# Two attentions on eight cores: a ring of three banks without the second transposition, and weighted sums paired over two column groups

### What does this kernel compute?

```python
# first attention, 16 heads, 256 tokens
scores = einsum('bhid,bhjd->bhij', q, k) * scale
kerple = -p * log1p(a * |i - j|)
combined = concat([scores over heads, kerple over heads], -1)      # 32 wide, at each (i, j)
hdn = gelu(combined @ w1 + b1, approximate=False)
refined = hdn @ w2 + b2
scores = scores + kerple + refined
weights = softmax(where(causal, scores, -inf))
out = einsum('bhij,bhjd->bhid', weights, v) @ w_o
# ... layernorm, modulation, 8 experts of 352, top 2 ...
# second attention, 16 heads of 8, in 4 groups
scores = einsum('bghsd,bgtd->bghst', Q, K) / sqrt(8)
attn = softmax(scores + mask)
out = einsum('bghst,bgtd->bghsd', attn, V) @ W_o.T
# ... then 4 layers of 4 experts of 512, top 2 ...
```

### What does the change do?

First attention: the transposed block stays in its bank, of which there are three in turn instead of two; the logits matmuls with w2 add onto it there, and the second transposition is gone. A transposition waits until the reduction of the step three back has read the bank. The hidden matmuls of step n are now issued ahead of the transposition of n+1. Second attention: the weighted sums of two batches are issued together, alternating between two column groups; the heads of the second half are dealt out so that two neighbouring batches lie in different groups; four buffers instead of two hold the turned probabilities. Of the first half's batches, the first two are now summed together after the expert stage, the last two after the turn of the last; two pairs of `keep_warm` become one of four.

```diff
--- before.py
+++ after.py
@@ -329,7 +329,7 @@
 
         b = k.bank
         self.proj_ps, self.pair_ps = b[0:2], ((b[2], b[5]), (b[4], b[6]))
-        self.t_ps, self.logit_ps, self.hid_ps = (b[2], b[5]), b[4], b[6:8]
+        self.t_ps, self.hid_ps = (b[2], b[4], b[5]), b[6:8]
 
         self.tail_ps = (b[0:2], b[6:8])
         self.qk_loaded = [sem(f"a0_qk_loaded{i}") for i in range(4)]
@@ -446,9 +446,8 @@
         at = PAIRS * h + c
         pe.wait_ge(self.rope_done, at + 1)
         since(pe, (self.s_even, self.s_odd)[c % 2], at // 2)
-        if h == 1 and c == 1:
-
-            pe.wait_ge(self.logit_out, UPB)
+        if h == 1 and c < 2:
+            pe.wait_ge(self.logit_out, (UPB - len(STEPS[STEPS_LOW - 1]), UPB)[c])
         for kb in range(h + 1):
             for hh in range(2):
                 r = slice(D0 * hh, D0 * hh + D0)
@@ -510,21 +509,25 @@
             half = n // STEPS_LOW
             pe.wait_ge(self.s_even, PAIRS // 2 * (half + 1))
             pe.wait_ge(self.s_odd, PAIRS // 2 * (half + 1))
-        since(pe, self.ta_out, n - 1)
-        since(pe, self.tb_out, n - 1)
-        for block, rows, cols in self.blocks(n):
-            mm = pe.transpose(self.t_ps[n % 2][:, cols], block, self.k.ident[0:rows, 0:rows])
+        since(pe, self.logit_out, sum(len(s) for s in STEPS[:max(0, n + 1 - len(self.t_ps))]))
+        for i, (block, rows, cols) in enumerate(self.blocks(n)):
+            mm = pe.matmul(self.step_ps(n)[:, cols], block, self.k.ident[0:rows, 0:rows], start=(i == 0), stop=False,
+                           is_transpose=True, skip_group_check=True)
         mm.then_inc(self.t_done, 1)
+
+    def step_ps(self, n):
+
+        return self.t_ps[n % len(self.t_ps)]
 
     def act_ta(self, act, n):
         act.wait_ge(self.t_done, n + 1)
-        act.activation(step_columns(self.ta, STEPS[n])[0:64], side_by_side(self.t_ps[n % 2][0:64, 0:self.width(n)], STEPS[n]),
+        act.activation(step_columns(self.ta, STEPS[n])[0:64], side_by_side(self.step_ps(n)[0:64, 0:self.width(n)], STEPS[n]),
                        ACT.Copy).then_inc(self.ta_out, 1)
 
     def dve_tb(self, dve, n):
         dve.wait_ge(self.t_done, n + 1)
         dve.tensor_copy(step_columns(self.tb, STEPS[n])[64:128],
-                        side_by_side(self.t_ps[n % 2][64:128, 0:self.width(n)], STEPS[n])).then_inc(self.tb_out, 1)
+                        side_by_side(self.step_ps(n)[64:128, 0:self.width(n)], STEPS[n])).then_inc(self.tb_out, 1)
 
     def pe_hidden(self, pe, n):
         if n == 0:
@@ -551,13 +554,8 @@
 
         w = self.width(n)
         pe.wait_ge(self.gelu_done, n + 1)
-        since(pe, self.logit_out, sum(len(s) for s in STEPS[:n]))
-        ps = self.logit_ps
-        for i, (block, rows, cols) in enumerate(self.blocks(n)):
-            pe.matmul(ps[:, cols], block, self.k.ident[0:rows, 0:rows], start=(i == 0), stop=False, is_transpose=True,
-                      skip_group_check=True)
         for half in range(2):
-            mm = pe.matmul(ps[64 * half:64 * half + 64, 0:w], self.w2, self.hid[:, n % 2, half * w:half * w + w],
+            mm = pe.matmul(self.step_ps(n)[64 * half:64 * half + 64, 0:w], self.w2, self.hid[:, n % 2, half * w:half * w + w],
                            start=False, stop=True, skip_group_check=True)
         mm.then_inc(self.logit_done, 1)
 
@@ -571,7 +569,7 @@
             off, _ = unit_columns(u)
             c0 = L - IG - IG * u
             dve.memset(self.wait_cell[:, u:u + 1], 0.0)
-            dve.tensor_tensor_reduce(self.probs[:, off:off + keys], self.logit_ps[:, i * keys:i * keys + keys],
+            dve.tensor_tensor_reduce(self.probs[:, off:off + keys], self.step_ps(n)[:, i * keys:i * keys + keys],
                                      self.add_tab[:, c0:c0 + keys], 1.0, 3.0 * NEG, ALU.add, ALU.max,
                                      self.top[:, u:u + 1]).then_inc(self.logit_out, 1)
 
@@ -813,7 +811,8 @@
         self.v = later.take([P, HALVES, G1, 32])
         self.q_round, self.k_round = later.take([P, R1 * P], F32R), later.take([P, P], F32R)
         self.q, self.kk = k.sb("a1_q", [P, R1 * P], F32R), k.sb("a1_k", [P, L], F32R)
-        self.masked, self.probs, self.turned = (later.take([P, n, BANK]) for n in (self.MASKED, self.SLOTS, 2))
+        self.masked, self.probs = (later.take([P, n, BANK]) for n in (self.MASKED, self.SLOTS))
+        self.turned = k.qk_place[:, 0:self.TURNED * BANK].rearrange("p (n t) -> p n t", n=self.TURNED)
         self.low, self.tot, self.inv, self.wait_cell = (later.take([P, HALVES, H1]) for _ in range(4))
         self.o = later.take([P, BANK])
         b = k.bank
@@ -831,7 +830,7 @@
              "s", "masked", "exp", "inv", "normed", "normed_pool", "turn", "turn_out", "last_out", "pv", "o_out", "wo", "x"))
 
 
-    MASKED, SLOTS = 2, 4
+    MASKED, SLOTS, TURNED = 2, 4, 4
     KEYS = (P, L)
     BATCH = tuple(BANK // n for n in KEYS)
     NB = tuple(H1 // n for n in BATCH)
@@ -841,9 +840,10 @@
         return self.NB[0] * h + n
 
     def heads(self, h, n):
+
+        c, r0 = (n, 0) if h == 0 else (n // 4 * 2 + n % 2, n // 2 % 2 * self.BATCH[1])
         for j in range(self.BATCH[h]):
-            p = self.BATCH[h] * n + j
-            yield j, p, p % R1, p // R1
+            yield j, self.BATCH[h] * n + j, r0 + j, c
 
     def pool_zero(self, pool, after):
 
@@ -930,7 +930,7 @@
         since(pe, self.masked_done, at - 1)
         for j, p, r, c in self.heads(h, n):
             rows = slice(32 * c, 32 * c + 3 * D1)
-            if c == 0 and r % (R1 // self.PARTS) == 0:
+            if (n == 0 or n == 2 and h == 1) and r % (R1 // self.PARTS) == 0:
 
                 pe.wait_ge(self.q_ready, self.PARTS * h + r * self.PARTS // R1 + 1)
             mm = pe.matmul(self.s_ps[at % 2][:, keys * j:keys * j + keys], self.q[rows, P * r:P * r + P], self.kk[rows, 0:keys],
@@ -1006,40 +1006,43 @@
     def act_turned(self, act, h, n):
         at = self.count(h, n)
         act.wait_ge(self.turn_done, at + 1)
-        since(act, self.pv_done, at - 1)
-        act.activation(self.turned[:, at % 2, :], self.turn_place(h, n), ACT.Copy).then_inc(self.turn_out, 1)
+        since(act, self.pv_done, (at - self.TURNED) // 2 + 1)
+        act.activation(self.turned[:, at % self.TURNED, :], self.turn_place(h, n), ACT.Copy).then_inc(self.turn_out, 1)
 
 
     def dve_turned(self, dve):
         at = sum(self.NB) - 1
         dve.wait_ge(self.turn_done, at + 1)
-        since(dve, self.pv_done, at - 1)
-        dve.tensor_copy(self.turned[:, at % 2, :], self.turn_place(1, self.NB[1] - 1)).then_inc(self.last_out, 1)
+        since(dve, self.pv_done, (at - self.TURNED) // 2 + 1)
+        dve.tensor_copy(self.turned[:, at % self.TURNED, :], self.turn_place(1, self.NB[1] - 1)).then_inc(self.last_out, 1)
 
     def pe_heads(self, pe, h, n):
-        at, keys = self.count(h, n), self.KEYS[h]
-        if n == 0:
+
+        first, keys = self.count(h, n - 1), self.KEYS[h]
+        if n == 1:
 
             pe.wait_ge(self.q_ready, self.PARTS * (h + 1))
-        if at + 1 == sum(self.NB):
+        if first + 2 == sum(self.NB):
+            pe.wait_ge(self.turn_out, first + 1)
             pe.wait_ge(self.last_out, 1)
         else:
-            pe.wait_ge(self.turn_out, at + 1)
-        for j, p, r, c in self.heads(h, n):
-            out = self.qo_ps[h][32 * c:32 * c + 32, P * r:P * r + P]
+            pe.wait_ge(self.turn_out, first + 2)
+        for pair in zip(self.heads(h, n - 1), self.heads(h, n)):
             for b in range(keys // P):
-                cols = slice(keys * j + P * b, keys * j + P * b + P)
-                mm = pe.matmul(out, self.v[:, b, c, :], self.turned[:, at % 2, cols], start=(b == 0),
-                               stop=(b == keys // P - 1), skip_group_check=True, tile_position=(0, 32 * c))
+                for i, (j, p, r, c) in enumerate(pair):
+                    cols = slice(keys * j + P * b, keys * j + P * b + P)
+                    mm = pe.matmul(self.qo_ps[h][32 * c:32 * c + 32, P * r:P * r + P], self.v[:, b, c, :],
+                                   self.turned[:, (first + i) % self.TURNED, cols], start=(b == 0),
+                                   stop=(b == keys // P - 1), skip_group_check=True, tile_position=(0, 32 * c))
         mm.then_inc(self.pv_done, 1)
 
     def act_heads(self, act, h):
-        act.wait_ge(self.pv_done, self.count(h, self.NB[h]))
+        act.wait_ge(self.pv_done, self.count(h, self.NB[h]) // 2)
         since(act, self.wo_done, h)
         act.activation(self.o, self.qo_ps[h], ACT.Copy).then_inc(self.o_out, 1)
 
     def dve_heads(self, dve, h):
-        dve.wait_ge(self.pv_done, self.count(h, self.NB[h]))
+        dve.wait_ge(self.pv_done, self.count(h, self.NB[h]) // 2)
         since(dve, self.wo_done, h)
         dve.tensor_copy(self.o, self.qo_ps[h]).then_inc(self.o_out, 1)
 
@@ -1728,9 +1731,9 @@
         a0.pe_transpose(pe, 0)
         setup.pe(pe, 2)
```

(9 more changed lines are left out.)

### Where does the old version spend its time?

How to read it: one execution, slowest core, us unless ns; L and a number is a source line. 1 busy time by engine, 2 the same in 40 slices (tenths; PEclk the granted TensorE clock), 3 DMA queues, 4 the chain that set the end, 5 groups by cost and what they waited for, 6 DMA issues and landing times.

```text
span 265.3 us, 5718 instructions; the slowest of 8 cores (258.3 to 265.3 us)
## 1 busy us (share of the span) xinstructions
PE 251.3 (95%) x1962; PEld 218.4 (82%) x1962; DVE 151.3 (57%) x645; ACT 133.3 (50%) x400; POOL 70.6 (27%) x128
## 2 busy tenths in 40 slices
PE   3799999987999999999999999999999999999995
PEld 2798888745667765899999987878898999999995
DVE  0367354568654567865778765678145445444532
ACT  2426313397536955811213663675554556666663
POOL 2045122301100030200310112055006643564442
PEclk9999957999999999999999999999999999999999
DMA  6987999700510001999700000000000000000000
GB/s 137 293 302 140 199 199 347 251 1 4 201 53 0 2 0 37 311 290 331 303 2 0 2 1 0 2 2 4 0 0 2 0 2 1 2 1 2 0 14 10
DMA packets 7900, 22.89 MB, mean 86 GB/s; under 512 B 608, under 2 KB 5216, under 8 KB 7232
## 3 DMA queue, kind: packets, MB, share of 16 engines
q1 hardware_dynamic: 7296, 20.71, 27.1%
q10 hardware_dynamic: 576, 1.82, 2.3%
HBM read 19.26 MB, written 0.13 MB: 73 GB/s over the span
## 4 chain that ended last, share of the span: by engine, by line
PE 86%; DVE 5%; DMA 3%; issue 2%; POOL 1%; ACT 1%; POOLq 0%; DVEq 0%
PE bank L1135 10%; PE bank L1161 10%; PE bank L758 8%; PE bank L539 7%; PE bank L423 7%; PE bank L1032 4%; PE bank L560 4%; PE bank L123 3%; PE bank L790 3%; PE bank L516 3%; PE bank L130 3%; DMA own<-in_own 3%; PE bank L154 3%; PE bank L557 2%; PE bank L455 2%
## 5 line engine op out<-in xcount | busy, mean ns | idle before, releaser
L1145 ACT ACTIVATE scores<-bank,pars 128x128 f32<-128x128 f32 x128 | 36.5, 370 | 21.8 <-PE bank L1135 21.7
L1135 PE MATMUL bank<-scores,e_w 128*128 128x128 f32 x256 | 34.6, 278 | 0.0
L1161 PE MATMUL bank<-scores,e_w 128*128 128x128 f32 x256 | 33.9, 276 | 0.0
L178 POOL TENSOR_TENSOR rstd<-var_plus_eps,neg_half 128x1 f32<-128x1 f32 x16 | 8.9, 554 | 88.2 <-DVE var_plus_eps L173 88.2
L1135 PEld LDWEIGHTS bank<-scores,e_w 128*128 128x128 f32 x256 | 31.1, 192 | 0.5 <-POOL scores L1115 0.2
L1161 PEld LDWEIGHTS bank<-scores,e_w 128*128 128x128 f32 x256 | 31.0, 192 | 0.0
L758 PE MATMUL bank<-qk,e_w 128*128 128x128 f32 (+1 forms) x192 | 26.1, 279 | 0.0
L758 PEld LDWEIGHTS bank<-qk,e_w 128*128 128x128 f32 (+1 forms) x192 | 22.9, 182 | 1.0 <-issue 0.3
L1184 DVE SCALAR_TENSOR_TENSOR scores<-bank,pars,scores 128x128 f32<-128x128 f32 x32 | 11.2, 350 | 21.4 <-PE bank L1161 17.5
L539 PE MATMUL bank<-e_w,mlp_w 128*128 128x192 f32 (+5 forms) x96 | 22.5, 361 | 0.3 <-issue 0.3
L767 ACT ACTIVATE rope_parts<-bank 128x256 f32<-128x256 f32 (+1 forms) x24 | 9.1, 379 | 26.3 <-PE bank L758 21.5
(11 more groups left out here) (165 smaller groups left out, 504.0 us busy)
## 6 DMA issues: line engine op xcount, KB each, us to landing
e_w<-in_e_w SPq DMA_DIRECT2D x4, 2048.0 KB, 20.8
e_w<-in_e_w SPq DMA_DIRECT2D x4, 960.0 KB, 13.0
e_w<-in_w_qk SPq DMA_DIRECT2D x4, 512.0 KB, 12.6
e_w<-kerple_shifted SPq DMA_DIRECT2D x2, 1024.0 KB, 15.6
a_w<-in_a_w SPq DMA_DIRECT2D x1, 1041.0 KB, 7.6
e_w<-kerple_shifted SPq DMA_DIRECT2D x2, 512.0 KB, 7.6
e_w<-in_wmod ACTq DMA_DIRECT2D x2, 384.0 KB, 9.5
e_w<-in_dist ACTq DMA_DIRECT2D x1, 756.0 KB, 9.5
```

The source lines that it names most:

```text
L1135: mm = pe.matmul(self.h_ps[g % self.UPS][:, P * fc:P * fc + P], self.w[:, i // HALVES, e, P * fc:P * fc + P], self.xe[:, g % self.XS, :], ...
L1145: op = act.activation(self.hid[:, g % self.HS, fc, :], self.h_ps[g % self.UPS][:, P * fc:P * fc + P], ACT.Gelu, bias=self.par(i // HALVES, ...
L1161: mm = pe.matmul(self.y_ps[g % 2][:, 0:P], self.w[:, i // HALVES, e, F1 + P * fc:F1 + P * fc + P], self.hid[:, g % self.HS, fc, :], start= ...
```

### What were the times without the change?

| what | value |
|---|---|
| time, median of 3 runs | 267.16 us (266.6 to 267.55) |
| profiled execution, own time | 267.28 us |
| its span on the slowest core (core 1) | 265.3 us, other cores 258.3 to 264.1 |
| TensorE busy | 251.3 us, 95% of the span |
| TensorE weight loads | 218.4 us, 82% |
| VectorE, ScalarE, GpSimd busy | 151.3, 133.3, 70.6 us |
| chain that ended last, by engine | TensorE 86%, VectorE 5%, DMA 3% |
| mean granted clock, die 0 and die 1 | 0.980 and 0.986 |

### What was predicted before the run?

TensorE was taken to end last in both attentions, with VectorE close behind in the second's loop. 267.2 less 5 (first attention) and 4 (second) gives 258.2, put at 258.7 us for unseen hand-offs; range 255 to 263.

### What happened to the run time?

The kernel now needs 3.5% less time.

| | before | after |
|---|---|---|
| time, median (4 runs each) | 267.36 us (266.6 to 267.71) | 257.7 us (257.2 to 258.3) |
| ratio, 95% interval | | 0.9645 (0.9613 to 0.9678) |
| profiled execution, own time | 267.28 us | 257.2 us |
| its span on the slowest core | 265.3 us | 255.2 us |
| TensorE busy | 251.3 us | 241.4 us |

The account below looks back on a forecast made before the run.

Parts of the forecast that it names:

- 0.5 us for hand-offs: Whole kernel: added to the summed 258.2 us for hand-offs that could not be seen, giving 258.7 us.
- First attention, what leaves: Second transposition: 48 instructions, 9.7 us busy, but 24 groups give about 6.5 us on the chain of waits.
- First attention, what comes back: Hidden matmuls sooner after the transposition, and the ring's wait for a reduction: 1.5 us given back, 5 us stay.
- the ring's wait: First attention: a transposition must wait for a reduction of three steps back; part of the 1.5 us given back.
- Second attention, what leaves: Twelve batches of weighted sums fall from 0.99 to 0.46 us each in two column groups: 6.4 us go.
- Second attention, what comes back: VectorE's 12.11 of 15 us caps the loop, with waits on its normalisation around the first half's heads: 4 us kept.
- The clock: Granted clock of 0.50 from 33 to 38 us; a 10 us stretch costs 5 us and may move, grow or go.
- The slower way: Both attentions: new waits drop the clock to 1.2 GHz for 10 us each, costing 10 us: 268.5 us; slower 0.03.

### Why was the prediction right?

The prediction was 258.7 us, and the time is 257.7 us. The main cause: TensorE set the end in both attentions, and it lost work there. On cores at full clock the first attention became 4.15 us shorter and the second 5.0 us, of a kernel of 267.36 us. With the first attention's half of the change alone the kernel took 261.97 us, and with the second's alone 261.32 us, against 266.5 us for the kernel before beside them.

The mechanism was right, and the number came out as near as it did partly by luck. The forecast was 5 and 4 us, less 0.5 us for hand-offs. The first attention gave 0.85 us less and the second 1.0 us more, which cancel; the 0.5 us for hand-offs did not show as a loss of their own, and the slowest core gained 0.5 us more than the cores at full clock.

**First attention, what leaves.** Forecast: 6.5 us on the chain for the second transposition, though it has 9.7 us of busy time. The pieces of the chain of core 2 before add up to 6.4 us for the 24 groups (0.17 to 0.50 us each). With the transposition put back into the changed kernel and the rest kept, TensorE was busy for 6.3 us more and the first attention took 5.5 us more at full clock. The 9.7 us would have been far too high, since in them each transposition's time overlaps its neighbours'; the chain's 6.5 us was near what leaves TensorE.

**First attention, what comes back: a term that was too small.** Forecast: 1.5 us, for copies that are waited for sooner and a ring that waits for a reduction. Measured: ring and order with the transposition kept cost 1.4 us, and taking the transposition out made TensorE idle for 0.8 us more. Together 2.2 us come back of 6.3, and 4.15 us stay instead of 5. Where they came back was only half foreseen. TensorE's waits after the change, core 1:

```profile
PE bank L542 <- issue: 0.5, 2, 0.3
PE bank L558 <- ACT hidden L550: 0.5, 1, 0.5
PE bank L542 <- ACT e_w L524: 0.5, 1, 0.5
...
PE bank L514 <- DVE row_max L572: 0.3, 1, 0.3
```

ScalarE's copy (L524) shows once, in the step that has no logits matmuls behind its transposition, and the reduction once. The two waits put down to "issue" are for no instruction that the profile names. In both, the hidden matmuls start 0.10 and 0.09 us after VectorE's copy (L529), which they need, has ended, so that copy is the likely cause; the kernel before has one such wait of 0.25 us:

```profile
88.69 0.43 DVE L529 COPY e_w<-bank 64x256 f32<-64x256 f32 x1
...
89.22 1.10 PE L542 MATMUL bank<-e_w,mlp_w 128*128 128x256 f32 x4 [0.24 <-issue]
```

The wait for GELU (L550) was not in the forecast. After exponentials ScalarE must load the table for GELU, and its program has the copy of step n+1 ahead of GELU of step n. Timeline of ScalarE, core 1:

```profile
80.30 0.35 ACT L524 ACTIVATE e_w<-bank 64x224 f32<-64x224 f32 x1 [0.45 <-PE bank L514]
80.67 1.28 ACT L550 ACT_TABLE_LOAD   x1
81.97 0.63 ACT L550 ACTIVATE hidden<-bank,own 128x448 f32<-128x448 f32 x1
```

TensorE's w2 matmuls start at 82.65 us, when this GELU is done, after 0.49 us of idle time. Before the change (core 2) the same load ended in time. The transposition came ahead of the hidden matmuls, so copy and load started earlier against the rest of the step, and what needs this GELU, the second transposition (L557) and w2, started only at 87.37 us, 0.35 us after its end:

```profile
85.08 1.28 ACT L547 ACT_TABLE_LOAD   x1
86.38 0.64 ACT L547 ACTIVATE hidden<-bank,own 128x448 f32<-128x448 f32 x1
...
87.37 0.36 PE L557 MATMUL bank<-own,scores 128*128 128x128 f32 x2
```

That the load is the cause of this 0.5 us is read from the trace; no kernel with an earlier load was run.

**The order of issue was treated as a cost; it is what makes the gain possible.** With the transposition issued ahead of the hidden matmuls again, and all else as changed, the kernel took 266.76 us against 266.64 us for the kernel before: the first attention lost as much as the second attention still gained. TensorE then waited 7.0 us in 14 waits (core 2) for the reduction that frees its bank. The forecast saw the ring's wait but named it only as a loss of the new form.

**Second attention, what leaves.** Forecast: a batch of eight matmul instructions falls from 0.99 to 0.46 us, if two column groups of 32 run like the two halves of 64 of the first attention's weighted sums (57 ns an instruction against 124). Measured: a pair takes 1.00 us where two batches took 1.98 (1.86 for the last two, which stood back to back), and TensorE's busy time in the second attention fell by 5.9 us against a forecast 6.4. The 124 ns were not one instruction's pace: in the trace each column group takes one instruction every 109 ns, and some 0.12 us are added to each run of them. Two groups run side by side, 7 ns apart. With the pair's batches one after the other in two groups sixteen instructions took 1.46 us, and in one group 1.86 us, with all calls, waits and buffers kept. The kernel with one group lost the whole gain of the stretch that ends with the last weighted sum (33.9 us, 33.35 before the change, 29.35 after). That the two groups run side by side agrees with the Trainium skill, page TensorEngine Tiling (Array Packing), section Key Properties: "Different tiles can execute LdWeights and Matmul in parallel".

**Second attention, what comes back: the term that was mis-sized most.** I took 2.4 us off, since VectorE had 12.11 of 15 us of work in the loop. The measured loss is 0.9 us: TensorE is busy for 5.9 us less and the second attention is 5.0 us shorter. One new wait of TensorE, for VectorE's copy of the last turned batch, has that size:

```profile
PE bank L1034 <- DVE qk L1017: 0.9, 1, 0.9
```

VectorE's share was near full and yet it held nothing up but this last hand-off. So the second attention gave 5.0 us and not 4.

**The clock.** Forecast: the wide part of the range. A stretch at 1.2 GHz still lies in the first attention's first steps on the cores that end last: core 4, the slowest after, has

```profile
38.00:43.00 5.00, 5.00 (x26) 4.66 (x25) 2.22 (x12) 1.05 (x4) 0.87 (x2) 0.50 1.00 327
```

and needs 24.1 us for the steps that take 18.55 us at full clock; before the change the slowest core needed 23.6 us where full clock needs 19.15. So it cost the slowest core 1.1 us more than before. It became rarer: in the profiled executions six of eight cores had it before and three after. The slowest core's span fell by 10.1 us all the same, because the core that ended last after the change began its first transposition 2.1 us earlier (28.0 us against 30.1; on all cores of both, these starts lie between 27.5 and 30.8 us). That the slowest core's gain of 9.7 us lies so near the 9.15 us of the undisturbed cores is partly chance.

The slower way, in which new waits lower the clock in both attentions, did not come: the granted clock is 1.00 in the second attention. In the first attention it is a real danger of the new form. In the two variants with more TensorE work or waits there (the transposition put back, and the old order) the stretch at 1.2 GHz cost up to 7.3 us in the first steps, and in the old order, where TensorE waits for reductions, one core had such a stretch in the later, one-unit steps, where no core of the profiled executions before and after the change had one.

### What carries over to other kernels?

Price work that leaves a saturated TensorE by its pieces on the chain, not by its busy time. Ask of every wait that the new form adds what stands on the engine between the event and the wait: here about 0.8 us of other matmuls hid a reduction of 0.5 us, and without them a change worth 9.7 us was worth nothing. Small matmuls with 32 output columns should change column group from one to the next, and it pays to deal out the work so that neighbours lie in different groups. When an order on one engine is turned round, follow it into the programs of the others: a copy that comes later can push a table load behind it into the open.

### What did the runs show of the hardware that was not expected?

- Sixteen matmul instructions of 128 x 32 weights in f32 took 1.86 us in one column group, 1.46 us as two blocks of eight in two groups, and 1.00 us in turn. In the second, the later block began before three matmuls of the earlier one, so overlap across column groups does not need a program that alternates; it only hides less, here about four instructions.
- The first matmul of a weighted sum starts 0.20 us after the last 128-column one (174.195 and 174.397 us, kernel before, core 2, from the trace), where neighbours of one shape start 0.11 us apart. Each run of weighted sums has such a gap at its start and at its end (175.185 and 175.388 us), and half the calls is half of these. The Trainium skill, page TensorEngine Tiling (Array Packing), section Key Properties, says that a change of tiling mode drains the engine; the trace agrees with a gap of that kind.
- A table load of 1.28 us was followed by its GELU 1.30 us after its start (80.67 and 81.97 us). The Trainium skill, page ScalarE: Activation LUTs, section What ACT_TABLE_LOAD costs, has about 1283 ns for the load, which agrees, and about 1380 ns of drain beside it, which no row here shows; the measurement decides.
- A stretch at 1.2 GHz cost 4.5 us in the first steps of the kernel before (23.6 against 19.15 us) and up to 7.3 us in the kernel with the second transposition put back (27.0 against 19.7 us). So a difference in the whole can be larger than the sum of its stretches at full clock, by 2.0 us there.
